# Side work of the last two batches moved between expert blocks, with x2's rows normalised by DVE

## The chip, the cores and the metric

The kernel runs on one core of a Trainium2 chip. The metric is the device time of one launch in microseconds (us); smaller is better. Three runs of the kernel before took 1154.01, 1160.82 and 1161.63 us, with a median of 1160.82 us. The engines are TensorE (PE), VectorE (DVE), ScalarE (ACT), GpSimd (POOL) and SyncE (SP), which here only starts transfers.

## The reference

One adaLN transformer layer over 16 batches of 512 tokens with 128 features, in float32. First comes attention with 16 heads of 8 features, a normalisation of its output over the whole batch, and the residual. Then each token is normalised again, routed to two of eight experts, and the two results are weighted and added:

```python
x = x + ga * _L0_attn_ref(h, L0_attn_Wq, L0_attn_Wk, L0_attn_Wv)
h = _layernorm(x, axis=-1) * (1 + cb) + sb
x = x + gb * _L0_ffn_ref(h, ...)          # per token: top 2 of 8 experts, softmax of the two logits
# one expert: (silu(x @ w1 + b1) * (x @ w2 + b2)) @ w3 + b3
```

## The kernel before

The program has two parts, one behind the other. The first runs over the 16 batches: a stage per batch computes the attention of one batch on PE, DVE and ACT, and between its matmuls carries side work of earlier batches. For a batch f the side work ends attention and routes the tokens. Its steps, by the names in the code, are: `end_stats`, `mean`, `end_square`, `var`, `end_shift` (statistics over the batch), `end_z` and `z_turn` (normalise, turn), `end_x2` (the residual: `x2_out`), `front_x2` and `front_sums` (mean and variance of each row, with an inverse root by some eleven dependent DVE operations), `front_norm2` (the rows of x2 normalised into `f_norm`), `front_rows` (scale and shift into `rows`, a tile of 130 floats per token), `row_copy` (a second copy, for the second expert), `h_turn`, `logits`, `front_choice` (the best two experts), `front_hits`, `pos`, `front_place` (the slot of each token in its expert's region of DRAM), `front_gap` and `front_score` (the two weights). Then POOL scatters the rows to their slots in `rows_dram` with indirect transfers: eight per batch, of 128 rows each (`scatter`, L1099).

The second part works on the routed rows in 39 blocks of 512 rows; "block n" is the iteration n of each engine's own loop. SP loads a block (`row_load`, seven blocks ahead, behind seven buffers). PE turns it (`turn`), multiplies (`up` for block n+1, in two halves, `down` for block n), and turns the result back (`back`, for block n-1). ACT copies the expert's weights for block n+2, adds the output bias (`out_bias`, writing `yt`), and applies `silu`; DVE multiplies the halves (`gate`) and weighs rows (`weigh`, writing `y_rows`); POOL scatters the weighted rows to DRAM with four indirect transfers a block (`scatter_y`, L1183). The first 19 blocks hold rows of batches 0 to 12. Block 19 and later ones may hold rows of any batch: SP's `row_load(19)`, at SP's iteration 12, waits in `group_ready` for all scatters, for DVE's table of the remaining blocks (`table_blocks(1, 3)`) and for eight copies in DRAM that fill the ends of regions (`idle_store`).

The side work of batches 14 and 15 doesn't fit into the stages and so is carried by the first expert blocks. Each engine has a function `piece(n)` with a table from block number to steps, run at the end of the engine's iteration n (on POOL and SP at its start, ahead of `scatter_y(n)` and `row_load(n + 7)`). PE has a second table, `middle(n)`, for fills between `up(n+1, 0)` and `back(n-1)`. Nothing is scheduled: an engine works through its list in this order and waits at semaphores. All side matmuls go through one PSUM bank, `misc`, in the order of `misc_table` at the top of the program: each `fill` first waits until the one before it in that table was read out. So the table at the top must have the order in which PE meets the fills.

Of the kernel before, what the change touches and what calls it, by code (L numbers as in the profile page):

```python
# [11 lines left out]
ALU = mybir.AluOpType  # L12
ACT = mybir.ActivationFunctionType
AX_X = mybir.AxisListType.X

P = 128
# [75 lines left out]
def misc_table():  # L92
    order = [(what, f, 0) for f in range(2) for what in FRONT]
    for b in range(NB + 1):
        order += [u[1:] for u in misc_uses(b)]
    order += [
        ("z_turn", 14, 0), ("mean", 15, 0), ("var", 15, 0), ("h_turn", 14, 0), ("z_turn", 15, 0), ("logits", 14, 0),
        ("pos", 14, 0), ("h_turn", 15, 0), ("logits", 15, 0), ("pos", 15, 0), ("count", 2, 0),
    ]
    return {u: n for n, u in enumerate(order)}  # L100
# [25 lines left out]
def build(nc, x, wqT, wkT, wvT, w1, b1T, w2, b2T, w3, b3, gate_w, cT, wmod, out):  # L126
    ctx = ExitStack()
    with ctx:
# [83 lines left out]
        f_shift = sb("f_shift", [P, TT])  # L212
# [182 lines left out]
        s_f_shift = sem("s_f_shift")  # L395
# [114 lines left out]
        def _(sp):  # L510
# [282 lines left out]
            def piece(n):  # L793

                steps = {
                    0: lambda: (inv_store(NB - 1, 1), inv_load(NB - 1, 1), mod_load(NB - 1)),
                    1: lambda: (x2_store(NB - 2), x_back_load(NB - 1)),
                    8: lambda: x2_store(NB - 1), 12: lambda: idle_store(),
                    20: lambda: (x2_load(NB - 2), x2_load(NB - 1)), 21: lambda: gate_load(),
                }  # L800
                if n == 4:
                    attention_over()
                if 4 <= n < 4 + (NB - 2) // 2:
                    x2_load(2 * n - 8)
                    x2_load(2 * n - 7)
                if n in steps:
                    steps[n]()
# [26 lines left out]
        def _(pool):  # L834
# [353 lines left out]
            def piece(n):  # L1188

                steps = {  # L1190
                    0: lambda: (scatter(NB - 3, 1), add_h(NB - 1)), 1: lambda: tokens(NB - 2), 3: lambda: tokens(NB - 1),
                    9: lambda: (front_slots(NB - 2), scatter(NB - 2, 0), scatter(NB - 2, 1)),
                    12: lambda: (front_slots(NB - 1), scatter(NB - 1, 0), scatter(NB - 1, 1)),
                }
                if n in steps:
                    steps[n]()
# [6 lines left out]
        def _(dve):  # L1203
# [188 lines left out]

            def front_sums(f):
# [21 lines left out]

            def front_shift2(f):

                dve.wait_ge(s_f_rstd, f + 1)
                dve.scalar_tensor_tensor(f_shift[:], f_mv[:, :, 0], -1.0, f_rstd[:], ALU.mult, ALU.mult).then_inc(s_f_shift, 1)
# [283 lines left out]
            def piece(n):  # L1703

                steps = {
                    0: lambda: (end_inv(NB - 1), end_x2(NB - 2), front_x2(NB - 2, range(TT)), front_sums(NB - 2),
                                front_shift2(NB - 2)),
                    2: lambda: (end_stats(NB - 1), front_rows(NB - 2)), 3: lambda: (end_mean(NB - 1), end_square(NB - 1)),
                    4: lambda: (end_var(NB - 1), end_shift(NB - 1)),
                    6: lambda: (end_x2(NB - 1), front_x2(NB - 1, range(TT)), front_sums(NB - 1), front_shift2(NB - 1)),  # L1710
                    7: lambda: (front_choice(NB - 2), front_hits(NB - 2)), 8: lambda: (front_rows(NB - 1), front_place(NB - 2)),
                    9: lambda: front_score(NB - 2), 10: lambda: (front_choice(NB - 1), front_hits(NB - 1)),
                    11: lambda: front_place(NB - 1), 12: lambda: (front_score(NB - 1), count(2), table_rest(), table_upto(3)),
                    13: lambda: table_blocks(1, 3),
# [57 lines left out]
        def _(act):  # L1772
# [104 lines left out]
            def front_norm2(f, tiles):  # L1877

                act.wait_ge(s_f_shift, f - NB + 3)
                act.wait_ge(s_f_scaled, f)  # L1880
                for t in tiles:
                    act.activation(f_norm[:, t], x2_out[:, t], ACT.Identity, bias=f_shift[:, t:t + 1],
                                   scale=f_rstd[:, t:t + 1]).then_inc(s_f_norm, 1)

# [46 lines left out]
            def piece(n):  # L1931

                steps = {
                    1: lambda: front_norm2(NB - 2, range(TT)), 2: lambda: row_copy(NB - 2),
                    5: lambda: (end_z(NB - 1), evacuate("h_turn", NB - 2)), 7: lambda: front_norm2(NB - 1, range(TT)),
                    8: lambda: front_gap(NB - 2), 9: lambda: (row_copy(NB - 1), evacuate("h_turn", NB - 1)),
                    11: lambda: front_gap(NB - 1),
# [68 lines left out]
        def _(pe):  # L2006
# [156 lines left out]
            def piece(n):  # L2163

                steps = {
                    8: lambda: fill("pos", NB - 2), 11: lambda: fill("pos", NB - 1),
# [4 lines left out]
            def middle(n):  # L2171

                steps = {
                    0: lambda: fill("z_turn", NB - 2), 3: lambda: fill("mean", NB - 1), 4: lambda: fill("var", NB - 1),
                    5: lambda: fill("h_turn", NB - 2), 6: lambda: fill("z_turn", NB - 1), 7: lambda: fill("logits", NB - 2),
                    9: lambda: fill("h_turn", NB - 1), 10: lambda: fill("logits", NB - 1), 12: lambda: fill("count", 2),
# [59 lines left out]
```

## Time and profile before

The profiled execution took 1160.29 us; its trace spans 1158.6 us.

| what | value |
|---|---|
| runs (median, lowest, highest) | 1160.82, 1154.01, 1161.63 us |
| profiled execution, and the span of its trace | 1160.29 us, 1158.6 us |
| PE, DVE, ACT, POOL busy, share of the span | 85%, 78%, 70%, 63% |
| attention stages end, expert blocks begin | about 842 us |
| last matmul of the last block | about 1128 us |

Times inside the trace count from the span's start. A row of the timeline gives start, duration, engine, line of the kernel, operation, and in brackets how long the engine stood idle before it and who released it; "remote" or "issue" as the releaser says that the trace shows none. The granted clock is TensorE's, as a share of full speed (1.00 is 2.4 GHz, 0.50 is 1.2 GHz).

### The profile page before, as it was taken

The numbers are of one execution on the slowest core, as the hardware profiler recorded it, in microseconds if no ns is written. First come the engines' busy times: TensorE is split into PE (matmuls) and PEld (weight loads), VectorE is DVE, ScalarE is ACT, GpSimd is POOL, SyncE is SP. The second block draws the span as 40 slices with busy tenths as digits, with TensorE's granted clock in tenths as the row PEclk, the third lists the DMA queues.
The fourth block names the chain that finished last, engine by engine and source line by source line (L and its number), as shares of the span: only waits on it lengthen the run. The fifth ranks groups of instructions, "written<-read, shape, count | busy, mean of one in ns | idle before, by whom it ended". The sixth has DMA issues, their size and how long they took to land.

```text
span 1158.6 us, 19369 instructions
## 1 busy us (share of the span) xinstructions
PE 983.5 (85%) x5725; PEld 371.3 (32%) x5725; DVE 904.6 (78%) x1891; ACT 812.1 (70%) x1563; POOL 726.6 (63%) x1198
## 2 busy tenths in 40 slices
PE   4698889999999999999999998887979764998870
PEld 2112222222222222222222222222256543665540
DVE  6798899999999989999898998997555553444566
ACT  2138898898888878888788896877756553656540
POOL 3843155687786867767777676556475646655662
PEclk9999999999999989899999998998799977999995
DMA  9868776784666756657577574322324524243346
GB/s 208 152 119 241 157 175 165 128 151 141 120 167 127 152 148 110 158 117 151 150 122 156 125 140 133 85 70 78 100 77 136 165 69 136 88 142 129 123 173 233
DMA packets 367832, 159.68 MB, mean 138 GB/s; under 512 B 289248, under 2 KB 332144, under 8 KB 364016
## 3 DMA queue, kind: packets, MB, share of 16 engines
q1 hardware_dynamic: 347376, 122.06, 47.5%
q0 software_dynamic: 11136, 19.61, 5.2%
q10 hardware_dynamic: 9216, 16.78, 4.4%
q8 instruction: 46, 0.75, 0.3%
q14 instruction: 58, 0.48, 0.1%
HBM read 87.85 MB, written 71.82 MB: 138 GB/s over the span
## 4 chain that ended last, share of the span: by engine, by line
PE 57%; DVE 15%; issue 10%; ACT 5%; another core or an unknown queue 3%; DMA 3%; POOL 3%; SPq 3%; ACTq 0%; DVEq 0%; POOLq 0%
PE bank L2096 17%; PE bank L2071 15%; DVE neg_max L1292 11%; PE bank L2083 6%; PE bank L2187 3%; PE bank L2024 3%; PE bank L2121 2%; ACT probs L1848 2%; PE bank L2119 2%; PE bank L2120 2%; PE bank L2196 1%; PE bank L2049 1%; PE bank L2027 1%; PE bank L2021 1%
## 5 line engine op out<-in xcount | busy, mean ns | idle before, releaser
L1292 DVE TENSOR_REDUCE neg_max<-bank 128x1 f32<-128x512 f32 x1024 | 643.4, 681 | 71.8 <-PE bank L2071 61.4
L1848 ACT ACTIVATE probs<-bank 128x512 f32<-128x512 f32 x1024 | 547.6, 613 | 107.9 <-PE bank L2083 82.4
L2071 PE MATMUL bank<-Kt,Qt 48*128 48x512 bf16 x1024 | 342.6, 402 | 50.4 <-DVE neg_max L1292 34.8
L2083 PE MATMUL bank<-Qt,Kt 51*128 51x512 bf16 x1024 | 338.2, 397 | 11.4 <-ACT probs L1848 7.5
L2096 PE MATMUL bank<-probs,Vt 128*16 128x512 f32 x2048 | 281.2, 622 | 0.0
L1183 POOL DMA_INDIRECT y_dram<-y_rows,row_in x156 | 153.5, 984 | 102.1 <-DVE y_rows L1733 59.0
L2071 PEld LDWEIGHTS bank<-Kt,Qt 48*128 48x128 bf16 x1024 | 73.9, 94 | 390.9 <-DVE neg_max L1292 319.9
L1099 POOL DMA_INDIRECT rows_dram<-rows,slot x128 | 129.7, 1014 | 49.5 <-issue 38.4
L1974 ACT ACTIVATE probs<-bank,w3b_cur 128x512 f32<-128x512 f32 x78 | 53.5, 687 | 85.5 <-PE bank L2121 50.7
L1726 DVE SCALAR_TENSOR_TENSOR probs<-bank,w3b_cur,probs 128x512 f32<-128x512 f32 x78 | 58.2, 747 | 56.0 <-ACT probs L1974 40.0
L2083 PEld LDWEIGHTS bank<-Qt,Kt 51*128 51x128 bf16 x1024 | 75.3, 94 | 54.6 <-ACT probs L1848 40.7
L2187 PE MATMUL bank<-probs,w3b_cur 128*128 128x512 f32 x156 | 76.7, 616 | 0.0
L2119 PE MATMUL bank<-ht_first,w_cur 128*128 128x512 f32 x156 | 70.9, 454 | 3.8 <-DVE probs L1726 3.6
L1659 DVE TENSOR_TENSOR ht_rest<-bank,ht_first 128x512 fp32r<-128x512 f32 x39 | 26.9, 690 | 60.1 <-ACT ht_first L1946 42.0
L2121 PE MATMUL bank<-ht_first,w_cur 128*128 128x512 f32 x156 | 64.1, 411 | 0.0
L2120 PE MATMUL bank<-ht_rest,w_cur 128*128 128x512 f32 x156 | 64.1, 411 | 0.0
L2196 PE MATMUL bank<-ident,yt 128*128 128x128 f32 x156 | 25.8, 290 | 41.6 <-ACT yt L1981 36.4
L892 POOL DMA_DIRECT2D Qt<-max_rows x64 | 43.9, 687 | 24.6 <-ACT max_rows L1799 24.5
L2096 PEld LDWEIGHTS bank<-probs,Vt 128*16 128x16 f32 x2048 | 33.7, 95 | 75.2 <-issue 57.6
L1857 ACT ACTIVATE o_sb<-bank 128x512 f32<-128x512 f32 x64 | 39.0, 610 | 9.9 <-PE bank L2096 9.7
L495 POOL CAST max_parts<-neg_max 128x32 bf16<-128x32 f32 x32 | 8.5, 264 | 58.9 <-DVE neg_max L1292 58.9
L1981 ACT ACTIVATE yt<-bank,w3b_cur 128x512 f32<-128x512 f32 x39 | 26.6, 682 | 23.3 <-remote 16.1
(254 smaller groups left out, 1256.9 us busy)
## 6 DMA issues: line engine op xcount, KB each, us to landing
o_dram<-o_sb ACTq DMA_DIRECT2D x64, 256.0 KB, 2.8
row_in<-rows_dram SPq DMA_DIRECT2D x39, 260.0 KB
Qt<-q_dram SPq DMA_DIRECT2D x64, 128.0 KB
Kt<-k_dram SPq DMA_DIRECT2D x64, 128.0 KB
y_in<-y_dram SPq DMA_DIRECT2D x16, 512.0 KB
q_dram<-q_parts SPq DMA_DIRECT2D x48, 128.0 KB, 4.8
k_dram<-k_parts SPq DMA_DIRECT2D x48, 128.0 KB, 5.8
rows_dram<-rows SPq DMA_DIRECT2D x4, 1040.0 KB, 5.8
```

Source lines behind the costliest of these rows:

```text
L1099: pool.indirect_dma_start(rows_dram, bass.IndirectOffsetOnAxis(ap=slot[:, k, t:t + 1], axis=0), rows[:, f % 2, k, t], None).then_inc(s_sca ...
L1183: pool.indirect_dma_start(y2_dram, bass.IndirectOffsetOnAxis(ap=row_in[n % RING][:, t, AT_TOKEN:AT_TOKEN + 1].bitcast(U32), axis=0), y_row ...
L1292: dve.tensor_reduce(neg_max[:, side, a, col:col + 1], score_a[m % 3][:], AX_X, ALU.max, negate=True).then_inc(s_max, 1)
L1726: dve.scalar_tensor_tensor(hidden[n % 2][:, c], up_value[c][:], w3b_cur[n % 3][:, AT_B2 + c:AT_B2 + c + 1], gate_act[c], ALU.add, ALU.mult ...
L1848: act.activation(probs[:, 4 * (j % 2) + (k ^ 1)], score_b[n % 3][:], ACT.Exp).then_inc(s_exp, 1)
L2071: pe.matmul(score_a[m % 3][:], Qt[b % BUFS][first:first + ROWS, n, P * c:P * c + P], Kt[b % BUFS][first:first + ROWS, n], start=True, stop ...
L2083: pe.matmul(score_b[m % 3][:], Kt[b % BUFS][first:first + ROWS + PARTS, n, P * c:P * c + P], Qt[b % BUFS][first:first + ROWS + PARTS, n], ...
L2096: ins = pe.matmul(pv_bank[32 * h:32 * h + 2 * DK, :], Vt[:, par, 4 * (N8 * a + n) + c], probs[:, 4 * (j % 2) + h], start=(c == 0), stop=(c ...
L2119: pe.matmul(to[:], w[:, 0, at], ht_first[n % 2][:], start=True, stop=False)
L2120: pe.matmul(to[:], w[:, 0, at], ht_rest[n % 2][:], start=False, stop=False)
L2121: ins = pe.matmul(to[:], w[:, 1, at], ht_first[n % 2][:], start=False, stop=True)
L2187: ins = pe.matmul(yt_bank[:], w3b_cur[n % 3][:, D * c:D * c + D], hidden[n % 2][:, c], start=(c == 0), stop=(c == HC - 1))
```

## The change

The side work of batches 14 and 15 is laid out anew over the blocks. `front_norm2` goes from ACT (four activations a batch, with a shift `f_shift` that DVE made first) to DVE (four subtract-and-multiply operations a batch, no shift). Batch 14's `front_rows` moves from block 2 to block 1, its `h_turn` from the middle of block 5 to the end of block 2, its `logits` from the middle of block 7 to the end of block 3, `front_choice` from 7 to 4, `pos` from the end of 8 to the middle of 5, `front_place` and `front_score` from 8 and 9 to 5. Batch 15's statistics move one block forward; its `end_x2` stays in block 6; its `front_rows` moves from 8 to 7, `front_choice` from 10 to 9, `front_place` and `front_score` from 11 and 12 to 10. POOL scatters batch 14 in block 6, not 9, and batch 15 in block 11, not 12. The count, the table and SP's copies in DRAM come one block earlier. The diff, cut to its changed lines:

```diff
     order += [
-        ("z_turn", 14, 0), ("mean", 15, 0), ("var", 15, 0), ("h_turn", 14, 0), ("z_turn", 15, 0), ("logits", 14, 0),
-        ("pos", 14, 0), ("h_turn", 15, 0), ("logits", 15, 0), ("pos", 15, 0), ("count", 2, 0),
+        ("z_turn", 14, 0), ("mean", 15, 0), ("h_turn", 14, 0), ("var", 15, 0), ("logits", 14, 0), ("pos", 14, 0),
+        ("z_turn", 15, 0), ("h_turn", 15, 0), ("logits", 15, 0), ("pos", 15, 0), ("count", 2, 0),
...
         f_rstd = sb("f_rstd", [P, TT])
-        f_shift = sb("f_shift", [P, TT])
...
         s_f_rstd = sem("s_f_rstd")
-        s_f_shift = sem("s_f_shift")
...
                     1: lambda: (x2_store(NB - 2), x_back_load(NB - 1)),
-                    8: lambda: x2_store(NB - 1), 12: lambda: idle_store(),
+                    8: lambda: x2_store(NB - 1), 11: lambda: idle_store(),
...
                     0: lambda: (scatter(NB - 3, 1), add_h(NB - 1)), 1: lambda: tokens(NB - 2), 3: lambda: tokens(NB - 1),
-                    9: lambda: (front_slots(NB - 2), scatter(NB - 2, 0), scatter(NB - 2, 1)),
-                    12: lambda: (front_slots(NB - 1), scatter(NB - 1, 0), scatter(NB - 1, 1)),
+                    6: lambda: (front_slots(NB - 2), scatter(NB - 2, 0), scatter(NB - 2, 1)),
+                    11: lambda: (front_slots(NB - 1), scatter(NB - 1, 0), scatter(NB - 1, 1)),
...
                     .then_inc(s_f_norm, 1)
+            def norm2_all(f):
+
+                for t in range(TT):
+                    front_norm2(f, t)
+
...
                                   mod_all[:, par, 0].unsqueeze(1).broadcast_to([P, TT, D]), ALU.add).then_inc(s_h_row, 1)
-
-            def front_shift2(f):
-
-                dve.wait_ge(s_f_rstd, f + 1)
-                dve.scalar_tensor_tensor(f_shift[:], f_mv[:, :, 0], -1.0, f_rstd[:], ALU.mult, ALU.mult).then_inc(s_f_shift, 1)
...
                 steps = {
-                    0: lambda: (end_inv(NB - 1), end_x2(NB - 2), front_x2(NB - 2, range(TT)), front_sums(NB - 2),
-                                front_shift2(NB - 2)),
-                    2: lambda: (end_stats(NB - 1), front_rows(NB - 2)), 3: lambda: (end_mean(NB - 1), end_square(NB - 1)),
-                    4: lambda: (end_var(NB - 1), end_shift(NB - 1)),
-                    6: lambda: (end_x2(NB - 1), front_x2(NB - 1, range(TT)), front_sums(NB - 1), front_shift2(NB - 1)),
-                    7: lambda: (front_choice(NB - 2), front_hits(NB - 2)), 8: lambda: (front_rows(NB - 1), front_place(NB - 2)),
-                    9: lambda: front_score(NB - 2), 10: lambda: (front_choice(NB - 1), front_hits(NB - 1)),
-                    11: lambda: front_place(NB - 1), 12: lambda: (front_score(NB - 1), count(2), table_rest(), table_upto(3)),
-                    13: lambda: table_blocks(1, 3),
+                    0: lambda: (end_inv(NB - 1), end_x2(NB - 2), front_x2(NB - 2, range(TT)), front_sums(NB - 2)),
+                    1: lambda: (norm2_all(NB - 2), front_rows(NB - 2), end_stats(NB - 1)),
+                    2: lambda: (end_mean(NB - 1), end_square(NB - 1)), 3: lambda: (end_var(NB - 1), end_shift(NB - 1)),
+                    4: lambda: (front_choice(NB - 2), front_hits(NB - 2)),
+                    5: lambda: (front_place(NB - 2), front_score(NB - 2)),
+                    6: lambda: (end_x2(NB - 1), front_x2(NB - 1, range(TT)), front_sums(NB - 1)),
+                    7: lambda: (norm2_all(NB - 1), front_rows(NB - 1)), 9: lambda: (front_choice(NB - 1), front_hits(NB - 1)),
+                    10: lambda: (front_place(NB - 1), front_score(NB - 1)),
+                    11: lambda: (count(2), table_rest(), table_upto(3)), 12: lambda: table_blocks(1, 3),
...
                 act.activation(w12_parts[:, at, 0], w12_parts[:, at, 1].bitcast(F32), ACT.Copy).then_inc(s_w_first, 1)
-            def front_norm2(f, tiles):
-
-                act.wait_ge(s_f_shift, f - NB + 3)
-                act.wait_ge(s_f_scaled, f)
-                for t in tiles:
-                    act.activation(f_norm[:, t], x2_out[:, t], ACT.Identity, bias=f_shift[:, t:t + 1],
-                                   scale=f_rstd[:, t:t + 1]).then_inc(s_f_norm, 1)
-
...
                 steps = {
-                    1: lambda: front_norm2(NB - 2, range(TT)), 2: lambda: row_copy(NB - 2),
-                    5: lambda: (end_z(NB - 1), evacuate("h_turn", NB - 2)), 7: lambda: front_norm2(NB - 1, range(TT)),
-                    8: lambda: front_gap(NB - 2), 9: lambda: (row_copy(NB - 1), evacuate("h_turn", NB - 1)),
-                    11: lambda: front_gap(NB - 1),
+                    2: lambda: (row_copy(NB - 2), evacuate("h_turn", NB - 2)), 4: lambda: end_z(NB - 1),
+                    5: lambda: front_gap(NB - 2), 8: lambda: (row_copy(NB - 1), evacuate("h_turn", NB - 1)),
+                    10: lambda: front_gap(NB - 1),
...
                 steps = {
-                    8: lambda: fill("pos", NB - 2), 11: lambda: fill("pos", NB - 1),
+                    2: lambda: fill("h_turn", NB - 2), 3: lambda: fill("logits", NB - 2),
...
                 steps = {
-                    0: lambda: fill("z_turn", NB - 2), 3: lambda: fill("mean", NB - 1), 4: lambda: fill("var", NB - 1),
-                    5: lambda: fill("h_turn", NB - 2), 6: lambda: fill("z_turn", NB - 1), 7: lambda: fill("logits", NB - 2),
-                    9: lambda: fill("h_turn", NB - 1), 10: lambda: fill("logits", NB - 1), 12: lambda: fill("count", 2),
+                    0: lambda: fill("z_turn", NB - 2), 2: lambda: fill("mean", NB - 1), 3: lambda: fill("var", NB - 1),
+                    5: lambda: fill("pos", NB - 2), 6: lambda: fill("z_turn", NB - 1),
+                    8: lambda: fill("h_turn", NB - 1), 9: lambda: fill("logits", NB - 1), 10: lambda: fill("pos", NB - 1),
+                    11: lambda: fill("count", 2),
```

On POOL, the expert part before, from batch 15's attention product (L1018) to the end. An L1183 row is `scatter_y`, L1099 is `scatter` to `rows_dram`, L1088 and L1090 prepare the slots and weights:

```order
L1053 IOTA rows 128x4 x2
L1183 DMA y_dram<-y_rows,row_in 24576x128 x24
L1088 CAST slot<-slot_f 128x8
L1090 COPY rows<-score 128x8
L1099 DMA rows_dram<-rows,slot 77824x130 x8
L1183 DMA y_dram<-y_rows,row_in 24576x128 x12
L1088 CAST slot<-slot_f 128x8
L1090 COPY rows<-score 128x8
L1099 DMA rows_dram<-rows,slot 77824x130 x8
L1183 DMA y_dram<-y_rows,row_in 24576x128 x108
```

The same stretch of POOL in the changed kernel, whose lines have other numbers:

```order
L1051 IOTA rows 128x4 x2
L1181 DMA y_dram<-y_rows,row_in 24576x128 x12
L1086 CAST slot<-slot_f 128x8
L1088 COPY rows<-score 128x8
L1097 DMA rows_dram<-rows,slot 77824x130 x8
L1181 DMA y_dram<-y_rows,row_in 24576x128 x20
L1086 CAST slot<-slot_f 128x8
L1088 COPY rows<-score 128x8
L1097 DMA rows_dram<-rows,slot 77824x130 x8
L1181 DMA y_dram<-y_rows,row_in 24576x128 x112
```

Each batch's eight transfers still stand in one piece; three blocks of `scatter_y` (12 transfers) lay between the two pieces, and five (20) do now.

On ACT, the end of block 1 and block 2 before. L1974 is `silu`, L1882 `front_norm2`, L1957 and L1965 the weight copies, L1981 `out_bias`, L1946 the turned block, L1839 `row_copy`:

```order
L1882 ACTIVATE f_norm<-x_out,f_shift,f_rstd 128x128 x4
L1952 TENSOR_LOAD block_e
L1952 ISA x2
L1957 ISA
L1957 ACTIVATE w_cur<-w_parts 128x1024
L1981 ACTIVATE yt<-bank,w3b_cur 128x512
L1946 ACTIVATE ht_first<-bank 128x512
L1974 ACTIVATE probs<-bank,w3b_cur 128x512
L1965 ISA
L1965 ACTIVATE w3b_cur<-w3b_all 128x261
L1974 ACTIVATE probs<-bank,w3b_cur 128x512
L1839 ACTIVATE rows<-rows 128x4x128
```

The same place in the changed kernel (L1801 is the copy of `h_turn` out of PSUM):

```order
L1941 TENSOR_LOAD block_e
L1941 ISA x2
L1946 ISA
L1946 ACTIVATE w_cur<-w_parts 128x1024
L1970 ACTIVATE yt<-bank,w3b_cur 128x512
L1935 ACTIVATE ht_first<-bank 128x512
L1963 ACTIVATE probs<-bank,w3b_cur 128x512
L1954 ISA
L1954 ACTIVATE w3b_cur<-w3b_all 128x261
L1963 ACTIVATE probs<-bank,w3b_cur 128x512
L1837 ACTIVATE rows<-rows 128x4x128
L1801 ACTIVATE h2T<-bank 128x512
```

The four normalisations are gone from ACT, and the copy of `h_turn` now stands at the end of block 2, behind `row_copy`, where it was in block 5.

On PE, from the end of block 2 on, the changed kernel (L2177 is `down(2)`, L2035 `h_turn` of batch 14, L2095 `turn(5)`, L2108 to L2110 `up(4, 0)`, L2027 the fill `var`, L2186 `back(2)`):

```order
L2177 MATMUL bank<-probs,w3b_cur 128x512 x2
L2035 MATMUL bank<-ident,rows 128x128 x4
L2095 MATMUL bank<-ident,row_in 128x128 x4
L2108 MATMUL bank<-ht_first,w_cur 128x512
L2109 MATMUL bank<-ht_rest,w_cur 128x512
L2110 MATMUL bank<-ht_first,w_cur 128x512
L2108 MATMUL bank<-ht_first,w_cur 128x512
L2109 MATMUL bank<-ht_rest,w_cur 128x512
L2110 MATMUL bank<-ht_first,w_cur 128x512
L2027 MATMUL bank<-y_sq,mean_mat 128x1
L2186 MATMUL bank<-ident,yt 128x128 x4
```

Before, no fill stood between `down(2)` and `turn(5)`; `h_turn` stood in the middle of block 5, between `up(6, 0)` and `back(4)`.

## Rows read from the trace of the kernel before

**Rows 1.** The page's first part: busy us, share of the span, instructions.

```profile
PE 983.5 (85%) x5725; PEld 371.3 (32%) x5725; DVE 904.6 (78%) x1891; ACT 812.1 (70%) x1563; POOL 726.6 (63%) x1198
```

**Rows 2.** Stretches: length, busy PE, PEld, DVE, ACT, POOL; clock, DMA share, GB/s.

```profile
858.00:908.00 50.00, 45.42 (x202) 31.45 (x202) 33.04 (x95) 34.90 (x61) 30.15 (x35) 0.97 0.36 112
920.00:937.00 17.00, 1.76 (x10) 1.14 (x8) 4.42 (x21) 2.56 (x4) 10.53 (x11) 0.67 0.36 108
960.00:977.00 17.00, 2.46 (x11) 1.47 (x10) 2.92 (x5) 2.23 (x3) 11.43 (x12) 0.70 0.44 129
```

**Rows 3.** Waits in 780 to 1159 us: total us, times, longest.

```profile
ACT yt L1981 <- remote: 16.1, 3, 6.3
```

**Rows 4.** Timeline, PE and ACT, the first long stop.

```profile
921.24 0.40 PE L2121 MATMUL bank<-ht_first,w_cur 128*128 128x512 f32 x1
...
928.39 0.69 ACT L1974 ACTIVATE probs<-bank,w3b_cur 128x512 f32<-128x512 f32 x1 [9.73 <-remote]
...
936.14 0.69 ACT L1981 ACTIVATE yt<-bank,w3b_cur 128x512 f32<-128x512 f32 x1 [6.05 <-remote]
...
936.88 1.11 PE L2196 MATMUL bank<-ident,yt 128*128 128x128 f32 x4 [15.24 <-ACT yt L1981]
```

**Rows 5.** Timeline of POOL there, first and last of 12 transfers.

```profile
918.69 0.98 POOL L1099 DMA_INDIRECT rows_dram<-rows,slot  x1 [0.78 <-issue]
...
932.62 0.96 POOL L1183 DMA_INDIRECT y_dram<-y_rows,row_in  x1 [0.30 <-issue]
```

**Rows 6.** Timeline of POOL in the second stop, first and last of 16.

```profile
954.43 0.98 POOL L1099 DMA_INDIRECT rows_dram<-rows,slot  x1 [0.78 <-issue]
...
973.82 0.96 POOL L1183 DMA_INDIRECT y_dram<-y_rows,row_in  x1 [0.30 <-issue]
```

**Rows 7.** Timeline in blocks 0 and 1: POOL's first and last of 8; ACT.

```profile
845.46 1.12 POOL L1099 DMA_INDIRECT rows_dram<-rows,slot  x1 [0.79 <-POOL rows L1090]
...
854.48 0.96 POOL L1099 DMA_INDIRECT rows_dram<-rows,slot  x1 [0.31 <-issue]
...
855.22 0.60 ACT L1946 ACTIVATE ht_first<-bank 128x512 fp32r<-128x512 f32 x1 [3.54 <-remote]
...
857.44 0.69 ACT L1974 ACTIVATE probs<-bank,w3b_cur 128x512 f32<-128x512 f32 x1 [1.63 <-remote]
```

**Rows 8.** Timeline of ACT: `out_bias` of blocks 1, 9, 11 and 13.

```profile
861.40 0.67 ACT L1981 ACTIVATE yt<-bank,w3b_cur 128x512 f32<-128x512 f32 x1
...
914.42 0.69 ACT L1981 ACTIVATE yt<-bank,w3b_cur 128x512 f32<-128x512 f32 x1
...
943.65 0.67 ACT L1981 ACTIVATE yt<-bank,w3b_cur 128x512 f32<-128x512 f32 x1
...
955.10 0.69 ACT L1981 ACTIVATE yt<-bank,w3b_cur 128x512 f32<-128x512 f32 x1 [0.27 <-PE bank L2187]
```

**Rows 9.** Timeline, block 2: ACT's `row_copy`, PE's `back`.

```profile
867.86 0.63 ACT L1839 ACTIVATE rows<-rows 128x512 f32<-128x512 f32 x1 [2.95 <-issue]
...
870.18 0.66 PE L2196 MATMUL bank<-ident,yt 128*128 128x128 f32 x4 [2.33 <-ACT yt L1981]
```

**Rows 10.** The tile f_norm: ns least/median/most, first and last start, form.

```profile
L1390 DVE TENSOR_SCALAR f_norm<-x_out,f_mv,f_rstd x56: 332/336/554, 186.5 to 809.8; 128x128 f32<-128x128 f32 x56
...
L1882 ACT ACTIVATE f_norm<-x_out,f_shift,f_rstd x8: 478/484/493, 858.9 to 900.0; 128x128 f32<-128x128 f32 x8
```

**Rows 11.** Timeline, block 2: a POOL transfer beside a DVE operation.

```profile
866.42 0.67 DVE L1409 TENSOR_TENSOR f_scaled<-f_norm,mod_all 128x512 f32<-128x512 f32 x1
866.60 1.33 POOL L1183 DMA_INDIRECT y_dram<-y_rows,row_in  x1 [0.31 <-issue]
```

**Rows 12.** Timeline of SP (copies in DRAM, loads of blocks), and PE's turn.

```profile
956.54 22.02 SPq L655 DMA_DIRECT2D rows_dram<-rows_dram  x8
982.04 5.40 SPq L674 DMA_DIRECT2D row_in<-rows_dram  x3
...
987.64 0.60 PE L2106 MATMUL bank<-ident,row_in 128*128 128x128 f32 x4
```

## Prediction

> **What bounds the kernel now.** The page's first part comes first: PE is busy for 85% of the span, and no other engine for more than 78% [rows 1]. The kernel is thus bound by PE, and what the change can win lies where PE stands still. The 40 slices of the page show that in the blocks, so the busy times by stretch come next. From 858 to 908 us PE works 45.42 of 50 us; from 920 to 937 it works 1.76 of 17, and from 960 to 977 2.46 of 17, at a granted clock of 0.67 and 0.70 [rows 2]. These two stops cost 15.24 and 14.54 us, 30 of the kernel's 1160, and everything else in the first 15 blocks is small beside them.
>
> What ends a stop? The list of waits says that ACT's output bias `yt` waited 16.1 us, in three waits, for something that the trace doesn't show [rows 3]. The timeline gives the place. PE's own last matmul row starts at 921.24 and is 0.40 us long, so on PE's rows `up` and `down` of the block are done by 921.64. Yet ACT's `silu`, which needs the one, starts at 928.39, and `yt`, which needs the other, at 936.14; only then, at 936.88, does PE go on [rows 4]. ACT and DVE have nothing else open that could hold these two. So PE's work is done, or is shown as done, and its signals arrive up to 16 us late. Beside this stands POOL: it issues 12 indirect transfers without a pause, 918.69 to 933.6, one every 1.27 us, namely batch 14's eight to `rows_dram` and block 9's four [rows 5]. In the second stop it issues 16, batch 15's eight and the four each of blocks 12 and 13, 954.43 to 974.8 [rows 6]. Both stops end 1.5 to 3 us after the last of them. A smaller case stands at the start of the blocks: eight transfers alone (batch 13's), 845.46 to 855.4, and ACT waits 3.54 and 1.63 us for PE's signals until 857.44 [rows 7]. I read this so: while POOL runs through such a train of transfers, PE's signals come late, and the stop lasts about as long as the train, less some five us at its start. The trace shows that they coincide, not why.
>
> Outside the stops a block takes 5.73 us, from `yt` of block 11 to that of block 13. Blocks 2 to 9, which carry side work, take (914.42 - 861.40) / 8 = 6.63 us [rows 8]. The side work therefore costs 8 x 0.90 = 7.2 us in them, and no better layout of it can win more there.
>
> **The change, part by part.**
>
> The scatters. Batch 14's eight transfers stand in one piece in block 6 as they did in block 9, batch 15's in block 11 as in block 12; none is taken away, and each piece is followed by four transfers of a block whose rows `weigh` has ready by then, or by eight, as now. Nothing in the rows says that a train is shorter at block 6 than at block 9. I count both stops as they are, at 0, with these bounds: a stop can shrink to that of rows 7 (5.2 us of waiting behind eight transfers), which wins 10.1 us for the first and 9.4 for the second; and it can grow by four transfers, 4 x 1.27 = 5.1 us, for each further block that is ready [rows 5 to 7].
>
> `row_copy` of batch 14. In block 2 ACT stood 2.95 us before it, since DVE made `rows` in block 2 as well; the bias behind it came late, and PE stood 2.33 us [rows 9]. DVE now makes `rows` in block 1, so this wait goes: -2.3 (between 0, if the new wait below takes its place, and -2.3).
>
> `front_norm2` leaves ACT: eight activations of 484 ns, 3.9 us in all [rows 10]. ACT's list is what `back` on PE waits for in rows 9, but only in some blocks, so I take half, -1.9 (0 to -3.9). The two `f_shift` of DVE go too; they are four columns wide, stood behind the root in the same blocks, and count as nothing.
>
> `front_norm2` comes to DVE: eight operations, whose like took 336 ns in the stages, 2.7 us [rows 10]. Batch 14's stand in block 1, ahead of `front_rows`, and delay what DVE does for blocks 2 and 3; batch 15's stand in block 7, where by my reading the first stop covers them. I take half, +1.3 (0 to +2.7). Operations of DVE can also hold a transfer of POOL: beside `f_scaled` one took 1.33 us, not 0.96, so 0.4 us more [rows 5, 11], which costs nothing while POOL has idle time. The Trainium skill (SBUF — State Buffer, section "SBUF: two separate sides") speaks against the move: in it a DVE operation in a two-port mode shuts GpSimd out of the shared port, and POOL can't write descriptors until it ends. The trace agrees that a transfer beside a DVE operation is longer. By that rule batch 15's four operations of 336 ns would lengthen POOL's train, and the stop, by 1.3 us, and the sum would be 1159.7 us.
>
> New waits. PE's `h_turn` and `logits` of batch 14 now stand behind `down(2)` and `down(3)`, and each must first see `mean` and `var` of batch 15 read out of `misc` by DVE, at the end of DVE's own block 2 and 3. Queued behind them on PE are `turn(5)` with `up(4, 0)`, and `turn(6)` with `up(5, 0)`; behind ACT's copy of `h_turn` are the weights of block 5 and the bias of block 2, for which `back(2)` waits. The trace has no such wait. The nearest is that of rows 9, a step waiting for DVE's work of the same block, 2.33 us on PE; the least is nothing, as `down` itself runs while `silu` and `gate` lead to that DVE step. Two places, 0 to +4.7; I take +1.0, nearer to nothing, since `down` covers most.
>
> The rest: `front_choice`, `pos`, `front_place`, `front_score`, the statistics of batch 15 and the table are the same operations in other blocks, on DVE, which was busy 33.04 of 50 us there [rows 2]: 0. Routing that ends a block earlier also wins nothing. `row_load(19)` was issued at 982.04 and its block is turned at 987.64, straight behind `down` [rows 12]; no wait for it shows, so that it could come earlier is worth 0.
>
> The sum is -2.3 - 1.9 + 1.3 + 1.0 = -1.9 us against the profiled execution's 1160.29 us (span 1158.6): **1158.4 us**. That execution lies 0.5 us below the runs' median of 1160.82. With all ends together the sum runs from -6.2 to +7.4, so 1154.1 to 1167.7 us.
>
> **The rivals.**
>
> *A stop shrinks.* If batch 14's train meets no ready block behind it, it is eight transfers long, as in rows 7, and 10.1 us are won: 1148.3 us. For it: in block 6 DVE's `end_x2` of batch 15 must wait for PE's `z_turn`; if that signal is held, DVE is held ahead of `weigh(6)`, and POOL has nothing more to issue. Against it: `z_turn` stands ahead of `back(5)`, early in the train. If both shrink, 1138.9 us.
>
> *A stop grows.* Batch 15's train in block 11 finds more ready blocks than before, or DVE's operations hold POOL: +5.1 for one, 1163.5 us, and 1168.6 for both. For it: POOL is already a block or two behind DVE when the second train starts, and two blocks were pending there [rows 6].
>
> *Slower: the copies in DRAM hold a load.* SP now starts the eight copies ahead of `row_load(18)`; before, that load was out by then. They took 22.02 us [rows 12]. Batch 15's stop lies over them, and PE turns block 18 two blocks, 11.5 us, after it resumes. If the copies can start only when the stop ends, because the signal of PE's `count` is held and DVE can't read it, the load comes 22.0 us after that, and with the 5.6 us from load to turn of rows 12 PE waits 22.0 + 5.6 - 11.5 = 16.1 us: 1174.5. It decides from copies that end more than some 6 us after PE resumes. Against it: `count` stands in block 11, a block or two ahead of the train's effect, and the copies would then run outside the stop and so probably faster.
>
> **How the numbers follow.** The stops stay as they are: 0.60, 1158.4 us, by itself 1154 to 1168. One shrinks: 0.15. Both: 0.06. One or both grow: 0.11. The late load: 0.05. Something not seen: 0.03. The range from 1147 to 1169 holds the first, the second and the fourth, and leaves out little more than one in ten. A measurement of this kernel can tell about 1% from no change, so below 1149.2 us is faster and above 1172.4 slower. Both stops shrunk and most of one shrunk give 0.17 faster; the late load and a part of the unseen 0.08 slower; 0.75 the same.
>
> **What would show it.** In the changed profile: two stops of PE of about 15 us, now some 17 us earlier for the first and 6 for the second, each under a train of POOL that begins with eight `rows_dram` transfers and ends one to three us before the stop does; no 2.33 us gap ahead of `back(2)`; blocks 2 to 5 at 6 to 6.5 us; a short wait of PE ahead of `h_turn` at the end of block 2; `row_load(18)` behind the copies without a wait in `turn(18)`. I am wrong if a stop's length doesn't follow the train, if a third stop appears, or if blocks 15 to 38, whose code doesn't change, take another time because they fall into step differently.

## The result, and the profile after

| | median, lowest to highest of 23 runs | profiled execution, span |
|---|---|---|
| before | 1158.89 us, 1151.05 to 1170.86 | 1160.29 us, 1158.6 us |
| changed | 1165.24 us, 1157.55 to 1177.15 | 1165.71 us, 1164.0 us |

The ratio is 1.0064, with a 95% interval of 1.0042 to 1.0087: slower by 0.64%, or 6.3 us by the medians. Some executions of either kernel fall in a slower state; the ratios leave these out and the medians hold them, so the two need not agree exactly. That lies in the 1% band that the prediction calls the same and inside its range, but the forecast was 1.9 us faster, so the sign is wrong.

The page's first part of the changed kernel shows no engine with more to do [rows 1]:

```profile
PE 981.1 (84%) x5725; PEld 372.6 (32%) x5725; DVE 904.9 (78%) x1897; ACT 808.1 (69%) x1555; POOL 726.3 (62%) x1198
```

The busy times by stretch (length, then PE, PEld, DVE, ACT, POOL, then clock, DMA share, GB/s) answer to the first and the last row of [rows 2]:

```profile
858.00:908.00 50.00, 43.27 (x188) 30.29 (x187) 33.95 (x103) 29.65 (x47) 28.94 (x36) 0.90 0.36 112
955.00:973.00 18.00, 1.91 (x9) 1.34 (x8) 1.56 (x3) 3.07 (x5) 10.29 (x11) 0.64 0.33 103
```

In the stretch of the side work PE works 43.27 of 50 us, where it worked 45.42, and at a granted clock of 0.90, not 0.97. PE's timeline in blocks 2, 5, 8 and 10 of the changed kernel says where it stands:

```profile
861.98 0.56 PE L2024 MATMUL bank<-y_mv,mean_mat 128*128 128x1 f32 x2 [1.78 <-DVE y_mv L1322]
...
863.71 0.63 PE L2109 MATMUL bank<-ht_rest,w_cur 128*128 128x512 f32 x1
...
868.54 0.60 PE L2035 MATMUL bank<-ident,rows 128*128 128x128 f32 x4
...
871.51 0.66 PE L2186 MATMUL bank<-ident,yt 128*128 128x128 f32 x4 [0.42 <-ACT yt L1970]
...
885.36 0.38 PE L2042 MATMUL bank<-hits,before 128*128 128x32 f32 x2 [1.83 <-DVE in_all L1314]
...
905.77 0.63 PE L2035 MATMUL bank<-ident,rows 128*128 128x128 f32 x4 [2.12 <-issue]
...
931.32 0.38 PE L2042 MATMUL bank<-hits,before 128*128 128x32 f32 x2 [2.23 <-DVE in_all L1314]
```

Four fills, `mean` of batch 15, `pos` of batch 14, `h_turn` and `pos` of batch 15, each stand in `middle(n)`, ahead of `back(n-1)` and `up(n+1, 1)`, and each reads what DVE makes in `piece(n-1)`. Together they keep PE waiting for 1.78 + 1.83 + 2.12 + 2.23 = 7.96 us. In the kernel before, the same four have no such wait but 0.99 us ahead of `h_turn` of batch 15, so 6.97 us are new. What DVE does meanwhile, in its timeline of the changed kernel, blocks 1, 4, 7 and 9:

```profile
858.45 1.11 DVE L1388 TENSOR_SCALAR f_norm<-x_out,f_mv,f_rstd 128x128 f32<-128x128 f32 x4
859.59 0.69 DVE L1412 TENSOR_TENSOR f_scaled<-f_norm,mod_all 128x512 f32<-128x512 f32 x1
860.32 0.69 DVE L1416 TENSOR_TENSOR rows<-f_scaled,mod_all 128x512 f32<-128x512 f32 x1
860.93 0.69 DVE L1320 BATCH_NORM_STATS2 y_stats<-y 128x6 f32<-128x512 f32 x1
861.65 0.18 DVE L1322 BATCH_NORM_AGGREGATE y_mv<-y_stats 128x2 f32<-128x6 f32 x1
...
881.43 0.18 DVE L1424 COPY logits<-bank 128x32 f32<-128x32 f32 x1
...
885.05 0.17 DVE L1314 TENSOR_TENSOR in_all<-ahead,hits 128x8 f32<-128x8 f32 x1
...
904.93 0.69 DVE L1416 TENSOR_TENSOR rows<-f_scaled,mod_all 128x512 f32<-128x512 f32 x1
...
931.01 0.17 DVE L1314 TENSOR_TENSOR in_all<-ahead,hits 128x8 f32<-128x8 f32 x1
```

In these stretches DVE doesn't idle; it is simply not done. Batch 15's statistics stand behind normalisation and rows of batch 14, and `front_choice` with `front_hits` is a chain of small operations 3.8 us long, 881.43 to 885.22. Batch 15's `rows` end at 905.62, and `h_turn` follows at 905.77; its wait grew by 1.13 us, about the 1.11 us of the four normalisations that now stand ahead. ACT waits too; its timeline of the changed kernel, block 2, the end of block 8 with block 9, and the second stop:

```profile
866.09 0.69 ACT L1963 ACTIVATE probs<-bank,w3b_cur 128x512 f32<-128x512 f32 x1 [4.86 <-PE bank L2110]
866.67 0.62 ACT L1837 ACTIVATE rows<-rows 128x512 f32<-128x512 f32 x1
869.17 0.60 ACT L1801 ACTIVATE h2T<-bank 128x512 f32<-128x512 f32 x1 [1.88 <-issue]
...
916.02 0.69 ACT L1970 ACTIVATE yt<-bank,w3b_cur 128x512 f32<-128x512 f32 x1 [3.06 <-remote]
921.71 0.60 ACT L1935 ACTIVATE ht_first<-bank 128x512 fp32r<-128x512 f32 x1 [5.00 <-remote]
...
968.69 0.69 ACT L1963 ACTIVATE probs<-bank,w3b_cur 128x512 f32<-128x512 f32 x1 [14.89 <-remote]
```

From `yt` to `yt`, block 2 takes 12.57 us, not 8.06, and block 5 8.65, not 7.11. Both stops of PE now stand under 16 transfers of POOL, the first from 901.63 to 921.59, the second from 948.42 to 968.34. PE's gaps there:

```profile
916.76 1.12 PE L2186 MATMUL bank<-ident,yt 128*128 128x128 f32 x4 [3.63 <-ACT yt L1970]
...
926.19 0.77 PE L2108 MATMUL bank<-ht_first,w_cur 128*128 128x512 f32 x1 [2.38 <-DVE probs L1724]
...
972.41 1.11 PE L2186 MATMUL bank<-ident,yt 128*128 128x128 f32 x4 [16.09 <-ACT yt L1970]
```

The first stop is no longer one gap but several, though its train grew from 12 transfers to 16; blocks 8 to 10, which hold it, take 36.9 us where blocks 8 to 10 before took 34.8. The second stop is again one gap, 16.09 us (956.32 to 972.41) where it was 13.92.

### The profile page after: what moved, and what is told of

The parts are those of the page before. It is cut to its first block, busy times and chain, and to the rows that moved or that the text cites. A ratio compares the mean times of both kernels' runs of the same rounds, so it can differ in the third digit from the quotient of the medians.

```text
span 1164.0 us, 19373 instructions
## 1 busy us (share of the span) xinstructions
PE 981.1 (84%) x5725; PEld 372.6 (32%) x5725; DVE 904.9 (78%) x1897; ACT 808.1 (69%) x1555; POOL 726.3 (62%) x1198
## 4 chain that ended last, share of the span: by engine, by line
PE 51%; DVE 13%; SPq 10%; issue 10%; another core or an unknown queue 4%; POOL 4%; ACT 3%; DMA 3%; ACTq 0%; DVEq 0%; POOLq 0%
PE bank L2085 15%; PE bank L2060 13%; DVE neg_max L1290 10%; PE bank L2072 5%; PE bank L2177 3%; PE bank L2110 2%; PE bank L2108 2%; PE bank L2109 2%; SPq L541 2%; SPq L534 2%; PE bank L2013 2%; PE bank L2186 1%; PE bank L2038 1%; ACT probs L1846 1%
## 5 line engine op out<-in xcount | busy, mean ns | idle before, releaser
L2085 PE MATMUL bank<-probs,Vt 128*16 128x512 f32 x2048 | 277.5, 615 | 0.0
L2108 PE MATMUL bank<-ht_first,w_cur 128*128 128x512 f32 x156 | 72.1, 462 | 8.3 <-DVE probs L1724 8.3
L2177 PE MATMUL bank<-probs,w3b_cur 128*128 128x512 f32 x156 | 77.6, 622 | 0.0
L2110 PE MATMUL bank<-ht_first,w_cur 128*128 128x512 f32 x156 | 65.0, 417 | 0.0
L2186 PE MATMUL bank<-ident,yt 128*128 128x128 f32 x156 | 26.2, 293 | 32.6 <-ACT yt L1970 29.7
L493 POOL CAST max_parts<-neg_max 128x32 bf16<-128x32 f32 x32 | 8.5, 266 | 58.9 <-DVE neg_max L1290 58.9
L1731 DVE TENSOR_TENSOR y_rows<-bank,row_in 128x512 f32<-128x512 f32 x39 | 26.6, 683 | 19.3 <-remote 16.5
```

The lines of the kernel that those rows point to most:

```text
L2085: ins = pe.matmul(pv_bank[32 * h:32 * h + 2 * DK, :], Vt[:, par, 4 * (N8 * a + n) + c], probs[:, 4 * (j % 2) + h], start=(c == 0), stop=(c ...
L2108: pe.matmul(to[:], w[:, 0, at], ht_first[n % 2][:], start=True, stop=False)
L2110: ins = pe.matmul(to[:], w[:, 1, at], ht_first[n % 2][:], start=False, stop=True)
L2177: ins = pe.matmul(yt_bank[:], w3b_cur[n % 3][:, D * c:D * c + D], hidden[n % 2][:, c], start=(c == 0), stop=(c == HC - 1))
```

## The experiments

Theory A: the loss is PE standing at those four fills. Theory B: the trains of transfers cost more where they stand now. Theory C: the normalisation is dear on DVE. All ratios are to the kernel before, timed on the same chip; three chips were used, on which it took 1157.6, 1140.5 and 1157.3 us.

| run | chip | median us | ratio | 95% interval |
|---|---|---|---|---|
| stats_first | 1 | 1163.34 | 1.0060 | 1.0026 to 1.0094 |
| fills_later | 1 | 1161.57 | 1.0039 | 1.0008 to 1.0071 |
| scatter_back | 1 | 1165.96 | 1.0052 | 1.0011 to 1.0092 |
| norm_only | 1 | 1159.34 | 1.0027 | 0.9991 to 1.0064 |
| spread2 | 2 | 1140.86 | 1.0007 | 0.9979 to 1.0035 |
| split4 | 2 | 1142.36 | 1.0010 | 0.9976 to 1.0044 |
| fills_scatter_back | 2 | 1140.36 | 0.9994 | 0.9963 to 1.0026 |
| norm_hturn_later | 2 | 1139.18 | 0.9990 | 0.9962 to 1.0017 |
| changed_again | 3 | 1165.33 | 1.0073 | 1.0040 to 1.0107 |
| fills_early | 3 | 1162.42 | 1.0058 | 1.0024 to 1.0093 |
| fills_later_2 | 3 | 1158.44 | 1.0020 | 0.9990 to 1.0051 |
| fills_back_2 | 3 | 1157.89 | 1.0003 | 0.9975 to 1.0031 |

**stats_first**: one fill relieved.

```diff
-   1: lambda: (norm2_all(NB - 2), front_rows(NB - 2), end_stats(NB - 1)),
+   1: lambda: (end_stats(NB - 1), norm2_all(NB - 2), front_rows(NB - 2)),
```

> The changed kernel, with the statistics of batch 15 put first in VectorE's work of block 1, ahead of the normalisation and the rows of batch 14. Theory A (TensorE stops at fills that stand in the middle of a block and read what VectorE makes in the step just before): the 1.78 us ahead of `mean` in block 2 fall under 0.5, block 2 falls from 12.57 us (yt of block 1 to yt of block 2) to about 9, and the time falls by 3 us, from 1165 to 1162. Theory B (the trains of transfers cost more where they stand now) and theory C (the normalisation is dear on VectorE): the time stays at 1165, since neither is touched.

The gap ahead of `mean` is gone and block 2 takes 8.79 us, as theory A says, but the time can't be told from the changed kernel's. PE's timeline of this run shows why:

```profile
860.37 0.56 PE L2024 MATMUL bank<-y_mv,mean_mat 128*128 128x1 f32 x2
...
884.34 0.38 PE L2042 MATMUL bank<-hits,before 128*128 128x32 f32 x2 [2.96 <-DVE in_all L1314]
```

PE reaches `pos` of batch 14 earlier and waits 2.96 us there, not 1.83; blocks 4 and 5 take 17.89 us, 2.3 more than in the changed kernel. So of the 3.8 us won in block 2 these two blocks give more than half back, 1.1 of it at this fill; where the rest goes, one trace doesn't show.

**fills_later** and **fills_later_2**: all four relieved. The edit of stats_first, and:

```diff
 # PE, piece(n): behind down(n)
+   5: lambda: fill("pos", NB - 2), 8: lambda: fill("h_turn", NB - 1), 10: lambda: fill("pos", NB - 1),
 # PE, middle(n): ahead of back(n - 1)
-   5: lambda: fill("pos", NB - 2), 8: lambda: fill("h_turn", NB - 1), 10: lambda: fill("pos", NB - 1),
```

> As stats_first, and TensorE's `pos` of batches 14 and 15 and `h_turn` of batch 15 stand behind `down` of the same block (5, 10 and 8), not ahead of `back`. Theory A: the gaps ahead of `mean`, `pos` and `h_turn` (1.78, 1.83, 2.12 and 2.23 us in the changed kernel) are gone, blocks 2 and 5 come back by 3.5 and 1.5 us, and the time falls by 6 us or more, to 1159 or less. Theories B and C: 1163 to 1165, the gain of stats_first at most.

> The kernel of fills_later again, beside the changed kernel on one chip. Theory A: 4 us less than changed_again, so a ratio to before of 1.001 to 1.004.

PE's timeline of fills_later, the rows that answer to the four gaps:

```profile
862.34 0.42 PE L2024 MATMUL bank<-y_mv,mean_mat 128*128 128x1 f32 x2
...
863.50 0.39 PE L2109 MATMUL bank<-ht_rest,w_cur 128*128 128x512 f32 x1
...
866.68 0.66 PE L2035 MATMUL bank<-ident,rows 128*128 128x128 f32 x4
...
883.95 1.88 PE L2177 MATMUL bank<-probs,w3b_cur 128*128 128x512 f32 x4
885.66 0.30 PE L2042 MATMUL bank<-hits,before 128*128 128x32 f32 x2
...
904.85 0.60 PE L2035 MATMUL bank<-ident,rows 128*128 128x128 f32 x4
...
929.10 0.37 PE L2042 MATMUL bank<-hits,before 128*128 128x32 f32 x2
```

No gap is left: PE does `up` and `down` while DVE finishes, and reaches each fill after its data. Blocks 2 and 5 take 8.55 and 7.47 us. On chip 3, beside the changed kernel, the ratio falls from 1.0073 to 1.0020 (6.9 us by the medians); nine of the twelve runs lie below the lowest of the changed kernel's eight. On chip 1, where the changed kernel itself wasn't timed, it is 1.0039, which beside the 1.0064 of the result is less than theory A expected, though the intervals overlap. So the four fills are most of the loss; that they are all of it these two runs don't show.

**scatter_back**: the scatters in blocks 9 and 12, SP's copies in 12.

```diff
-   6: lambda: (front_slots(NB - 2), scatter(NB - 2, 0), scatter(NB - 2, 1)),
-   11: lambda: (front_slots(NB - 1), scatter(NB - 1, 0), scatter(NB - 1, 1)),
+   9: lambda: (front_slots(NB - 2), scatter(NB - 2, 0), scatter(NB - 2, 1)),
+   12: lambda: (front_slots(NB - 1), scatter(NB - 1, 0), scatter(NB - 1, 1)),
```

> The changed kernel, with only the scatters put back to where they were: batch 14 in block 9, batch 15 in block 12, and SP's copies in block 12. Theory B: the time comes back to that of before, 1159 (ratio 1.000). Theory A: the gaps ahead of `mean` in block 2, `pos` in 5, `h_turn` in 8 and `pos` in 10 stay and with them 1165 (ratio 1.005 to 1.006). Theory C also says 1165.

PE's four gaps stay, 1.73, 2.30, 2.10 and 1.76 us, and the loss with them (1.0052). Theory B falls as the main cause.

**norm_only** and **norm_hturn_later**: the normalisation alone, in the kernel before; then with one fill moved.

```diff
-   2: lambda: (end_stats(NB - 1), front_rows(NB - 2)),
+   2: lambda: (end_stats(NB - 1), norm2_all(NB - 2), front_rows(NB - 2)),
-   8: lambda: (front_rows(NB - 1), front_place(NB - 2)),
+   8: lambda: (norm2_all(NB - 1), front_rows(NB - 1), front_place(NB - 2)),
 # norm_hturn_later too, PE: fill("h_turn", NB - 1) from middle(9) to piece(9)
```

> The kernel before, with one part of the change alone: x2's rows of the last two batches normalised by VectorE right ahead of `front_rows`, in blocks 2 and 8, and no normalisation by ScalarE. Everything else stands as before. Theory C: the normalisation on VectorE costs most of the loss, so 1163 to 1165. Theories A and B: 1158 to 1160, within 1.5 us of before.

> As norm_only (the kernel before with the normalisation on VectorE), and `h_turn` of batch 15 put behind `down` of block 9, not ahead of `back` in it. In norm_only PE has a gap of 2.13 us ahead of this `h_turn`, which the kernel before has not. Theory A (the normalisation costs only because a fill of PE stands right behind the longer step of DVE): the gap is gone and the time is that of before, 1157 to 1158.5. Theory C (DVE's own time for the normalisation costs): 1160, as norm_only.

PE's timeline of norm_only has one new gap, while the one ahead of `back(2)` [rows 9] grew from 2.33 to 3.62 us:

```profile
911.40 0.66 PE L2050 MATMUL bank<-ident,rows 128*128 128x128 f32 x4 [2.13 <-DVE placed L1505]
```

norm_only is 1.0027 with an interval that holds 1. With that fill behind `down`, its row has no gap and the ratio is 0.9990. The two ran on different chips and their intervals overlap; but in the second all eight operations are on DVE and no loss is seen (interval 0.9962 to 1.0017), so theory C falls as the main cause.

**fills_early**: the suspected cause put into the kernel before, and nothing else.

```diff
-   2: lambda: (end_stats(NB - 1), front_rows(NB - 2)),
+   2: lambda: (front_rows(NB - 2), end_stats(NB - 1)),
 # PE: pos of 14 and 15 from piece(8) and piece(11) to middle(8) and middle(11)
```

> The kernel before, with the suspected cause alone put into it: batch 15's statistics behind batch 14's rows in VectorE's block 2, and `pos` of batches 14 and 15 ahead of `back` in the middle of blocks 8 and 11, one step after VectorE's `front_hits`, not behind `down`. Scatters, normalisation and all else as before. Theory A: gaps of about 2 us of PE ahead of `mean` in block 3 and `pos` in blocks 8 and 11, and 3 to 6 us more than before (ratio 1.003 to 1.005). Theory B and theory C: no change, within 1 us of before.

PE's timeline of this run:

```profile
859.52 0.35 PE L2035 MATMUL bank<-y_mv,mean_mat 128*128 128x1 f32 x2 [0.24 <-DVE y_mv L1324]
...
897.36 0.60 PE L2053 MATMUL bank<-hits,before 128*128 128x32 f32 x2 [3.49 <-DVE in_all L1316]
...
920.71 0.60 PE L2053 MATMUL bank<-hits,before 128*128 128x32 f32 x2 [2.64 <-DVE ahead L1316]
```

The ratio is 1.0058, against 1.0073 of the changed kernel on the same chip: most of the loss, from two `pos` a few lines earlier. `mean` I had wrong: without the normalisation ahead of it on DVE it waits 0.24 us, not 2.

**changed_again**: the changed kernel as the control.

> The changed kernel itself, on one chip with the three kernels that follow, since the two chips so far differ by 1.5% in the time of the kernel before. All theories: ratio to before 1.005 to 1.008, as in the result.

**fills_scatter_back** and **fills_back_2**: the edits of fills_later and of scatter_back together.

> As fills_later, and the scatters back in blocks 9 and 12 as in the kernel before (scatter_back and fills_later together). If the waits of TensorE's fills and the place of the scatters are two separate causes: the sum of both gains, 1159 to 1160 (ratio 1.001 to 1.002), and only the normalisation is left. If the place of the scatters is no cause (theory A alone): 1161, as fills_later.

> The kernel of fills_scatter_back again, beside changed_again and fills_later_2 on one chip. If the place of the scatters costs by itself: 1 to 3 us less than fills_later_2, at the time of before. If it costs nothing: within 1 us of fills_later_2, and the difference between the two earlier runs came from the two chips.

0.9994 and 1.0003: the loss is gone, with batch 14's rows in block 1 and the normalisation on DVE still in it. On chip 3 it is 0.17% below fills_later_2, well inside the intervals; whether the place of the scatters costs a few us once the fills are relieved stays open.

**spread2** and **split4**: the scatters cut in pieces, on top of fills_later.

```diff
 # spread2, POOL
-   6: lambda: (front_slots(NB - 2), scatter(NB - 2, 0), scatter(NB - 2, 1)),
+   6: front_slots and tiles 0, 1 of scatter(NB - 2, 0); 7: its tiles 2, 3; 8, 9: the same of scatter(NB - 2, 1)
+   11 to 14: the same for NB - 1
 # split4, POOL
+   6: front_slots, scatter(NB - 2, 0); 8: scatter(NB - 2, 1); 11 and 13: the same for NB - 1
```

> As fills_later, and the eight transfers of each scatter are issued two to a block, in blocks 6 to 9 (batch 14) and 11 to 14 (batch 15), each pair ahead of the four of that block. Theory T (PE's signals come late because POOL runs a long train without a pause, so what counts is how many transfers stand in one piece): neither stop of PE is longer than 5 us, blocks 6 to 14 take about 7.3 us (six transfers of 1.22 us each), and the time falls by some 10 us, to 1151. Rival P (the sixteen extra transfers must be made up for by POOL wherever they stand): the waits are as long in sum, spread over eight blocks, and the time stays within 3 us of 1161. A late load of block 18, which waits for all of batch 15, would show as a gap of PE ahead of `turn` of block 18.

> As fills_later, and each scatter is cut in two pieces of four transfers: batch 14 in blocks 6 and 8, batch 15 in blocks 11 and 13, so that eight (four of the scatter, four of the block) stand in a row, not twelve or sixteen. Theory T: each piece costs what eight transfers cost in the block 0 train, about 5 us of waiting, so four times 5 us against two stops of 14 to 17 us: 5 to 10 us less, 1151 to 1156. Rival P: within 3 us of 1161.

Theory T, on which the prediction's reading of the stops rests, misses its forecast: neither comes near ten us below before. But the trains didn't come out as meant: behind a piece, POOL found the rows of the next block ready and went on without a pause. Its timeline of spread2, first and last of 14 transfers without a pause:

```profile
885.10 0.98 POOL L1097 DMA_INDIRECT rows_dram<-rows,slot  x1 [0.78 <-issue]
...
901.58 0.96 POOL L1097 DMA_INDIRECT rows_dram<-rows,slot  x1 [0.30 <-issue]
```

Its trains are 14, 10, 14 and 10 long, those of split4 8, 12 and 16. So whether short trains would win time stays open. What does fall is that a stop lasts as long as its train: under the 14 transfers, 17 us long, PE's longest gap is 6.26 us, and the longest of all is 6.72.

In the waits from 780 us to the end (total, times, longest), ACT's rows of spread2 whose releaser the trace doesn't show:

```profile
ACT probs L1965 <- remote: 38.7, 12, 6.6
...
ACT ht_first L1937 <- remote: 12.2, 4, 4.4
ACT h2T L1803 <- remote: 4.5, 1, 4.5
ACT yt L1972 <- remote: 2.1, 1, 2.1
```

and of fills_later, from which both edits start:

```profile
ACT probs L1963 <- remote: 22.8, 7, 8.5
ACT ht_first L1935 <- remote: 17.4, 7, 4.5
ACT yt L1970 <- remote: 5.9, 4, 2.0
ACT h2T L1801 <- remote: 4.5, 1, 4.5
```

The sum is 57.5 us in spread2 and 51.4 in split4; fills_later has 50.6, fills_later_2 58.9. Cutting the scatters changed neither the sum nor, by much, the longest wait: that falls from 14.9 us in the changed kernel to 8.5 already in fills_later, whose scatters stand in one piece. This agrees with rival P, but doesn't show it. What makes the signals late wasn't found.

## Why the prediction was wrong

**The step that failed** is "The rest: `front_choice`, `pos`, `front_place`, `front_score`, the statistics of batch 15 and the table are the same operations in other blocks, on DVE, which was busy 33.04 of 50 us there [rows 2]: 0." The operations are the same, but `pos` of batch 14 moved from behind `down(8)` to ahead of `back(4)`, that of batch 15 likewise, and the statistics behind 2.5 us of other work. DVE's busy share says nothing about that: DVE isn't short of time, PE only asks too early. The term was put at 0 and measured 5.84 us of waits (`mean` 1.78, `pos` 1.83 and 2.23; that of `mean` only together with the normalisation ahead of it, as fills_early has 0.24 without). Taking all four waits out brings 1.0073 to 1.0020, putting two of them into the kernel before gives 1.0058: most of the loss. The fourth, `h_turn` of batch 15, belongs to `front_norm2` below.

**New waits**, +1.0. I looked at `h_turn` and `logits` of batch 14. Neither makes PE wait (the row at 868.54 has no gap): both stand behind `down`, which covers them, as I argued. ACT waits 1.88 us for `h_turn`, which I didn't count. The rule I used, covered behind `down`, should have been turned on the fills that `middle` holds, ahead of `back`.

**`row_copy`**, -2.3: it came. PE's gap ahead of `back(2)` is 0.42 us, not 2.33 [rows 9]. But the 1.78 us ahead of `mean` stand in the same block, so the block as a whole got longer, not shorter.

**`front_norm2`**, -1.9 and +1.3: the four operations of a batch take 1.11 us together, not 4 x 336 ns. Batch 15's were thought covered by the first stop, but PE waits for them ahead of it: `h_turn` waits 1.13 us more than before, and so it does in norm_only (2.13 us, not 0.99). norm_hturn_later has both halves and stands at 0.9990, which agrees with a net near nothing; the halves weren't measured apart. A transfer of POOL beside batch 15's four (902.91) took 0.96 us, one beside batch 14's (858.25) 1.01. So the price that the prediction worked out by the rule of the Trainium skill (SBUF — State Buffer, "SBUF: two separate sides"), 1.3 us more on a train, doesn't show here.

**The scatters**, 0: near for the second stop, which came 7 us earlier and is 16.09 us long, 2.2 more than before, in one execution each. The first train grew to 16 transfers, as in the rival in which a stop grows, but its stop broke up, and blocks 8 to 10 took 36.9 us, not 34.8. That a stop lasts about as long as its train was the wrong reading: at 16 transfers each, one stop holds PE 16.09 us in one piece, the other 3.63 at most. The 10 us of the rival in which a stop shrinks didn't come either, neither here nor in spread2.

**The late load**: it didn't happen. SP's timeline of the changed kernel [rows 12]:

```profile
950.20 23.85 SPq L653 DMA_DIRECT2D rows_dram<-rows_dram  x8
974.80 6.88 SPq L672 DMA_DIRECT2D row_in<-rows_dram  x3
```

The copies ended at 974.05, 1.6 us after PE went on (972.41), not 22 us after, and no gap stands ahead of `turn(18)`.

**Blocks 15 to 38**, unchanged, took 151.6 us from `yt(14)` to `yt(38)` in the changed kernel and 149.9 before; over the other runs of one execution each it ranges widely (157.5 us in fills_later), so single traces can't price a difference of this size; the ratios do.

## What to carry to other kernels

When side work is moved in a hand-written order, ask of each consumer what its engine does between the producer's start and the consumer's turn: a fill right behind the producing step waited about 2 us here, the same fill one `down` later did not. Check this for every moved pair, also those whose operations don't change, and don't let a low busy share of the producer stand in for it. Waits in a row can share their slack, so relieve them together before judging one.

## What the runs showed of the hardware

A short wait of PE cost more than its length. In block 2 of the changed kernel PE runs at 1.2 GHz (granted clock 0.50 from 858 to 863 us) after a 1.90 us gap at 854.54, and with 1.78 us more ahead of `mean` it stays there: the next `up` has matmuls of 0.63 us (863.71), and from `mean` to `h_turn` pass 6.56 us. In fills_later PE is also at 1.2 GHz ahead of `mean`, after 1.35 and 0.98 us of gaps, but goes through without that wait: the same matmuls take 0.39 us (863.50), at 2.4 GHz, and the same way takes 4.34 us. changed_again, with 1.23 and 0.98 us of gaps like fills_later and then 1.79 ahead of `mean`, takes 6.57 us for it; fills_later_2, without the wait, 4.60. So the clock added about 2 us to a wait of 1.78. The granted clock is the last but two of each row, first the changed kernel, then fills_later:

```profile
863.00:872.00 9.00, 8.58 (x34) 6.09 (x32) 1.99 (x7) 3.99 (x7) 4.21 (x7) 0.73 0.43 127
...
863.00:872.00 9.00, 8.43 (x41) 6.04 (x40) 5.21 (x11) 5.51 (x10) 6.03 (x8) 1.00 0.47 138
```

The length of POOL's train doesn't set the length of PE's stop: under 16 transfers in a row PE stood 16.09 us in one gap at the second stop of the changed kernel, and no longer than 3.63 at its first; under 14 in spread2, 6.26.
